# Mixer, queries, keys, values and output projection in whole float32 instead of split operands, in a decoder layer on one core

## Chip, cores and metric

One core of a Trainium2 chip runs the whole layer. The metric is the device time of one execution in microseconds, as the median of several runs; the profile is of one further execution.

## Reference

One decoder layer on x of 4 batches, 512 tokens, 128 features, in float32. Each of the three parts takes the layernorm of its input and adds its result to x. Cut to what matters:

```python
# mixer: a decaying state, here with a closed form per channel
xi = silu(x @ Win + bin_)                     # 128 -> 256
h  = h * 0.9 + xt[:, :, None] * Bp            # scan over the tokens
y  = einsum('bij,ji->bi', h, Cp) + Dp * xt
x1 = x + y @ Wout + bout                      # 256 -> 128

# cross attention, 16 heads of 8, over 154 context rows
query, key, value = q @ Wq.T + bq, c @ Wk.T + bk, c @ Wv.T + bv
attn = softmax(where(mask == 0, -1e9, query . key / sqrt(8)))
x2 = x1 + (attn . value) @ Wo.T + bo

# experts: 8, two per token, by Sinkhorn-normalised gates
scores = (x2n @ router_w.T + router_b) / max(temperature, 0.1)
gates  = sinkhorn(scores, 3);  top2 = top_k(gates, 2)
out = x2 + sum over the two of gate * ((relu(x2n @ wg) * (x2n @ wp)) @ wo)
```

## The kernel before

Activations are kept transposed, features on the 128 partitions and the 512 tokens of a batch along the free dimension, so that one product of 128 features by 512 tokens fills a bank of the accumulator memory. Where float32 precision is wanted, an operand is split into a high half (a cast to the reduced type float32r, mostly by ScalarE) and a low half (the operand minus the high half, by VectorE or GpSimd), and the helper three_pass adds three products: high by high, high by low, low by high.

The order of the work of all engines is one list, STEPS, of (step, batch, number). Each engine's program walks it and issues its own part of each step, in order, with waits on semaphores. STEPS begins with the set-up and the mixer and queries of batch 0. Then, for each batch b, it has slots: 24 units of scores whose maxima over the context VectorE takes (line 1285), then the split and transposition of the maxima, then 20 units of scores in the other layout, of which ScalarE takes the exponential (line 908) and TensorE the product with the values (lines 1713 and 1716, whole float32). Into these slots lists of positions such as QUERIES_AT, KV_AT, MIX_AT and POST_AT place the steps of other batches: the queries, keys and values of batch b+1, the mixer of batch b+2, the end of attention of batch b-1 with its norm and logits.

The steps that the text speaks of: win (x by Win, two products of 512 columns into pA and pB), exp_neg, one_plus, sigmoid and xi (the activation), xi_hi and xi_lo (its split, ScalarE and GpSimd), mix_product (xi by wscan into pA and by wskip into pB, twelve passes, lines 1635 and 1639), scan (VectorE, which closes mixT), x1, the norm ahead of attention, hi and lo (split of the transposed norm into act_hi and act_lo, lines 881 and 1242), q_product, ctx_hi and ctx_lo with kv_product, attn_hi and attn_lo with out_product (act_post, lines 918 and 1316). TensorE waits for both halves before each product; hence for instance

```python
                elif step == "win":
                    pe.wait_ge(s_hi["mix"], b + 1)
                    pe.wait_ge(s_lo["mix"], b + 1)
                    pe.wait_ge(s_winsplit, 2)
```

After the attention of batch 3 the tokens of batches 0 and 1, which GpSimd has scattered to rows sorted by expert (line 747), go through the experts in tiles of 128 rows, and batches 2 and 3 through all experts.

Of the kernel before, what the change touches and what calls it, by code (L numbers as in the profile page):

```python
# [5 lines left out]
P = 128  # L6
# [17 lines left out]
def build_decoder(nc, x, ctx_seq, mask, Win, bin_, Bp, Cp, Dp, Wout, bout, Wq, bq, Wk, bk, Wv, bv,  # L24
# [39 lines left out]
    with ExitStack() as ctx:  # L64
# [13 lines left out]
        win = [sb("win_hi", [P, INNER], F32R), sb("win_lo", [P, INNER], F32R)]  # L78
        wscan = [sb("wscan_hi", [P, HI, D], F32R), sb("wscan_lo", [P, HI, D], F32R)]
        wskip = [sb("wskip_hi", [P, HI, D], F32R), sb("wskip_lo", [P, HI, D], F32R)]  # L80
# [8 lines left out]
        proj = [sb("proj_hi", [P, 4, D], F32R), sb("proj_lo", [P, 4, D], F32R)]  # L89
# [5 lines left out]
        rwT = [sb("rwT_hi", [P, E], F32R), sb("rwT_lo", [P, E], F32R)]  # L95
        rb_row = sb("rb_row", [P, E])
# [29 lines left out]
        act_in = [sb("act_hi", [P, S], F32R), sb("act_lo", [P, S], F32R)]  # L126
        act_post = [sb("act_post_hi", [P, S], F32R), sb("act_post_lo", [P, S], F32R)]
        cT = [sb("cT_hi", [P, KEYS], F32R), sb("cT_lo", [P, KEYS], F32R)]
        cR = [sb("cR_hi", [P, 4, Q], F32R), sb("cR_lo", [P, 4, Q], F32R)]
# [9 lines left out]
        xi = [sb("xi_hi", [P, HI, S], F32R), sb("xi_lo", [P, HI, S], F32R)]  # L139
# [54 lines left out]
        def normed_of(b):  # L194
# [3 lines left out]
        res = sb("res", [P, NB, T, D])  # L198
        x3 = [sb("x3_hi", [P, 2, S], F32R), sb("x3_lo", [P, 2, S], F32R)]
# [4 lines left out]
        win_raw = setup_f[:, 0:INNER]  # L204
        wout_raw, wscan_f, wskip_f = (
            setup_f[:, INNER + i * HI * D:INNER + (i + 1) * HI * D].rearrange("p (h d) -> p h d", h=HI)
            for i in range(3))
# [7 lines left out]
        hid_hi, hid_lo = ([xi[p][:, 0, :], xi[p][:, 1, :], act_in[p][:, :]] for p in range(2))  # L215
# [13 lines left out]
        sortT = xi  # L229
# [35 lines left out]
         s_small, s_proj, s_winsplit, s_mixw, s_kones, s_seg) = (sem(n) for n in (  # L265
# [3 lines left out]
             "router_weights_step", "proj_split_step", "win_split_step",  # L269
# [3 lines left out]
        (s_ctx, s_ctxT, s_chi, s_clo, s_vps, s_ksplit, s_v, s_kscr, s_kst) = (  # L273
            sem(n) for n in ("ctx_in_ready", "ctx_transposed", "ctx_hi", "ctx_lo",
# [6 lines left out]
        s_cnT, s_cnhi, s_cnlo = (sem(n) for n in ("attn_transposed", "attn_hi_ready", "attn_lo_ready"))  # L281
        (s_win, s_eneg, s_eplus, s_lnp, s_sig, s_xi, s_xihi, s_xilo, s_mix, s_scan, s_mixT, s_mixtr, s_x1, s_x1b) = (
            sem(n) for n in ("win_product", "exp_neg_ready", "one_plus_exp", "log_ready", "sigmoid_ready", "xi_ready", "xi_hi", "xi_lo",
# [71 lines left out]
        FIRST_QUERIES_AT = [6, 9, 9, 10, 11, 12, 13, 14, 15, 16, 16, 16]  # L355
        FIRST_KV_AT = [18, 18, 20, 25, 26, 26, 26, 27]
        FIRST_MIX_AT = [7, 7, 11, 13, 13, 14, 16, 16, 16, 17, 17, 18, 18, 19, 20, 20, 20, 21, 21,
                        25, 26, 28, 31, 32, 32, 33, 33]
        LAST_AT = [3, 3, 6, 6]
        QUERIES_AT = [0, 4, 4, 4, 7, 7, 8, 9, 10, 11, 11, 11]  # L360
        KV_AT = [15, 15, 17, 25, 26, 26, 26, 27]
        MIX_AT = [0, 0, 5, 9, 9, 9, 13, 13, 13, 13, 14, 14, 15, 15, 16, 15, 15, 16, 16,
                  19, 22, 24, 26, 27, 27, 28, 28]
        POST_AT = [12, 12, 14, 25, 26, 26, 26, 29, 33, 33, 33, 35, 30]
# [9 lines left out]
        TAIL_AT = [-1, 0, 0, 1, 2, 2, 2, 4, 6, 6, 6, 12, 8]  # L374
# [14 lines left out]
        def mix_in(b):  # L389
            return [("norm_stats", b, "mix"), ("norm_scale", b, "mix"), ("norm", b, "mix"), ("norm_T", b, "mix"),  # L390
                    ("hi", b, "mix"), ("lo", b, "mix"), ("win", b, 0), ("exp_neg", b, 0), ("exp_neg", b, 1),
                    ("one_plus", b, 0), ("one_plus", b, 1), ("sigmoid", b, 0), ("sigmoid", b, 1), ("xi", b, 0),
                    ("xi", b, 1), ("xi_hi", b, 0), ("xi_lo", b, 0), ("xi_hi", b, 1), ("xi_lo", b, 1)]
# [5 lines left out]
        def queries(b):  # L399
            return [("norm", b, "att"), ("norm_T", b, "att"), ("hi", b, "att"), ("lo", b, "att"),  # L400
                    ("q_product", b, 0)] + [("q_split", b, n) for n in range(5)] + [
                ("q_park", b, 0), ("q_fetch", b, 0)]

        def keys_values(b):
            return [("ctx_T", b, 0), ("ctx_hi", b, 0), ("ctx_lo", b, 0), ("kv_product", b, 0), ("k_split", b, 0),
# [17 lines left out]
        def post(b):  # L423
            return [("attn_T", b, 0), ("attn_hi", b, 0), ("attn_lo", b, 0), ("out_product", b, 0), ("x2", b, 0),
# [5 lines left out]
        WIN, XI = m0.index(("win", 0, 0)), m0.index(("xi", 0, 0))  # L430
        STEPS = (m0[:1] + [("setup_win", 0, 0)] + m0[1:2] + [("ones", 0, 0)] + m0[2:3]
                 + [("setup_mix", 0, 0), ("mix_weights", 0, 0)] + m0[3:WIN] + [("mix_weights", 0, 1)] + m0[WIN:]
                 + [("setup_proj", 0, 0)] + kv0[:3] + o0[:2] + [("setup_mask", 0, 0)] + m1[:1] + o0[2:6] + kv0[3:5]
                 + o0[6:] + q0[:4] + kv0[5:] + q0[4:] + [("mask_T", 0, 0)] + m1[1:] + [("load_x", 0, 0)])
# [99 lines left out]
        def _(sp):  # L534
# [3 lines left out]
            sp.dma_start(win_raw, Win).then_inc(s_wwin, 16)  # L538
# [1347 lines left out]
```

## Time and profile before

| | us |
|---|---|
| median of 3 runs | 404.63 (402.04 to 404.82) |
| profiled execution: span from first to last instruction | 400.8 |
| TensorE busy | 323.2 |
| VectorE busy | 240.8 |
| ScalarE busy | 149.7 |
| GpSimd busy | 146.1 |

PE is TensorE, DVE VectorE, ACT ScalarE, POOL GpSimd, SP SyncE. L12 is line 12 of the kernel. Tiles are given as out<-in. Matmuls overlap one another, so their durations include what the next one hides; the pace of a stream is read from the starts, or from the chain of waits, where each piece stands only with what it adds. The chain of waits is followed back from the last instruction of the span, at each step to what released it; "issue" is time in which the engine waited for nothing that the profile shows. PEclk is the clock granted to TensorE as a share of the full one, 2.4 GHz; its two levels are 1 and 0.5.

### The profile page before, as it was taken

To read this page: it belongs to the slowest core of one execution; us is meant where nothing else is said; L and a number is where in the kernel's file an instruction comes from. 1 tells how busy PE (TensorE), PEld (TensorE's weight loads), DVE (VectorE), ACT (ScalarE), POOL (GpSimd) and SP (SyncE) were. 2 spreads that over 40 slices of the span, in tenths; PEclk is the share of its full clock that TensorE was granted. 3 is DMA by queue.
4 is the path that set the end of the run, shared out by engine and by line. 5 is a ranking of instruction groups with operands and counts; after the bars stand their busy time and mean duration, and the time that the engine had idled before them with its cause. 6 is when DMAs were issued, how large, how long until landed. Compare 5 with 4: busy or idle time off the path is not lost.

```text
span 400.8 us, 5634 instructions
## 1 busy us (share of the span) xinstructions
PE 323.2 (81%) x1763; PEld 208.0 (52%) x1775; DVE 240.8 (60%) x681; ACT 149.7 (37%) x298; POOL 146.1 (36%) x179
## 2 busy tenths in 40 slices
PE   1455567689988989888987689747989889899995
PEld 1343345463465634544434434335877767588883
DVE  6686375862397751895359881115456289977662
ACT  2403403506635256434533055312645422233231
POOL 7332203112022150553004037601365673665663
PEclk9985695969997899998998699955899999999999
DMA  4301710251004249143201001532101530342000
GB/s 102 83 1 49 170 41 0 61 115 38 2 1 104 61 100 284 31 110 81 74 0 55 0 19 41 156 83 53 33 24 37 189 97 16 114 156 72 5 0 26
DMA packets 31401, 26.86 MB, mean 67 GB/s; under 512 B 5856, under 2 KB 28066, under 8 KB 31157
## 3 DMA queue, kind: packets, MB, share of 16 engines
q1 hardware_dynamic: 30125, 24.40, 23.7%
q0 software_dynamic: 1248, 2.11, 1.6%
q8 instruction: 15, 0.25, 0.3%
q14 instruction: 13, 0.11, 0.1%
HBM read 19.53 MB, written 7.23 MB: 67 GB/s over the span
## 4 chain that ended last, share of the span: by engine, by line
PE 49%; DVE 22%; issue 9%; POOL 7%; DMA 6%; ACT 4%; SPq 2%; POOLq 0%; DVEq 0%; ACTq 0%
DVE nmax_mask L1285 6%; PE pC L1716 3%; PE pS L329 3%; PE pC L1713 3%; PE pS L1478 3%; POOL sort_scr L747 3%; PE pS L330 3%; PE pS L331 3%; PE pS L1481 2%; PE pS L1669 2%; PE pS L1536 2%; PE pS L1672 2%; PE pG L1453 1%; DMA q_stack<-sort_scr 1%; PE pT L1613 1%
## 5 line engine op out<-in xcount | busy, mean ns | idle before, releaser
L1285 DVE TENSOR_REDUCE nmax_mask<-pS 128x3 f32<-128x462 f32 (+1 forms) x96 | 52.7, 576 | 18.2 <-PE pS L1672 17.4
L908 ACT ACTIVATE prob<-pS 128x512 f32<-128x512 f32 x80 | 43.8, 596 | 23.8 <-PE pS L1487 13.5
L1669 PE MATMUL pS<-k_stack,q_stack 72*128 72x154 bf16 x256 | 36.4, 248 | 3.6 <-DMA q_stack<-q_scr 3.6
L785 POOL TENSOR_TENSOR xi_lo<-late,xi_hi 128x512 fp32r<-128x512 f32 x22 | 28.6, 1302 | 20.6 <-ACT xi_hi L968 20.5
L1672 PE MATMUL pS<-mbias,ident_bf 128*128 128x462 bf16 (+1 forms) x96 | 35.7, 372 | 0.0
L764 POOL DMA_INDIRECT out_scr<-expert_y,meta x23 | 22.6, 984 | 20.9 <-ACT expert_y L957 15.7
L1669 PEld LDWEIGHTS pS<-k_stack,q_stack 72*128 72x128 bf16 x256 | 21.9, 107 | 11.9 <-issue 6.0
L968 ACT CAST xi_hi<-late 128x512 fp32r<-128x512 f32 x22 | 13.7, 621 | 36.8 <-DVE late L1341 36.8
L806 POOL TENSOR_TENSOR xi_lo<-late,xi_hi 128x512 fp32r<-128x512 f32 x8 | 10.0, 1276 | 47.5 <-ACT xi_hi L895 47.5
L1666 PE MATMUL pS<-mbiasT,ident_bf 128*128 128x128 bf16 x72 | 17.7, 246 | 11.5 <-DVE nmax_mask L1285 11.4
L1478 PE MATMUL pS<-q_stack,k_stack 75*128 75x512 bf16 (+1 forms) x64 | 24.6, 384 | 2.3 <-ACT prob L908 1.3
L1306 DVE RECIPROCAL rz<-pG 128x16 f32<-128x16 f32 x16 | 4.1, 255 | 32.7 <-PE pG L1453 32.6
L1341 DVE TENSOR_TENSOR late<-late,pS 128x512 f32<-128x512 f32 x32 | 22.0, 687 | 1.9 <-POOL xi_lo L785 0.2
L1481 PE MATMUL pS<-mbiasT,ident_bf 128*128 128x512 bf16 x59 | 22.4, 380 | 0.0
L915 ACT COPY ctxg<-pC 128x512 f32<-128x512 f32 x16 | 9.4, 585 | 27.9 <-PE pC L1716 27.9
L1666 PEld LDWEIGHTS pS<-mbiasT,ident_bf 128*128 128x128 bf16 x72 | 7.8, 109 | 21.6 <-DVE nmax_mask L1285 18.2
L1713 PE MATMUL pC<-prob,v_rem 128*128 128x512 f32 x32 | 18.2, 653 | 0.4 <-ACT prob L908 0.4
L1716 PE MATMUL pC<-prob,v_main 128*32 128x512 f32 x128 | 18.0, 637 | 0.0
L747 POOL DMA_INDIRECT sort_scr<-late,pick_row x16 | 15.9, 991 | 4.6 <-issue 4.6
L773 POOL TENSOR_TENSOR wgp_lo<-wgp_raw,wgp_hi 128x512 fp32r<-128x512 f32 x8 | 10.2, 1292 | 19.8 <-ACT wgp_hi L855 19.8
L1335 DVE SCALAR_TENSOR_TENSOR late<-pA,prob 128x512 f32<-128x512 f32 x16 | 11.0, 688 | 9.1 <-PE pA L331 9.1
L790 POOL TENSOR_SCALAR ffn_veps<-ffn_mv 128x4 f32<-128x4 f32 x4 | 0.9, 226 | 41.3 <-DVE ffn_mv L1220 41.3
(397 smaller groups left out, 839.9 us busy)
## 6 DMA issues: line engine op xcount, KB each, us to landing
prob<-w_scr SPq DMA_DIRECT2D x16, 256.0 KB, 3.4
q_stack<-q_scr SPq DMA_DIRECT2D x9, 384.0 KB
q_scr<-q_parts SPq DMA_DIRECT2D x12, 128.0 KB, 2.4
k_stack<-k_scr SPq DMA_DIRECT2D x36, 40.0 KB
sort_scr<-blank SPq DMA_DIRECT2D x5, 258.0 KB, 8.6
q_stack<-sort_scr SPq DMA_DIRECT2D x5, 258.0 KB, 2.8
res<-in_x_dram SPq DMA_DIRECT2D x4, 256.0 KB, 5.0
wgp_raw<-in_L_ffn_wg_dram SPq DMA_DIRECT2D x1, 1024.0 KB, 8.0
```

What stands on the lines that cost most here:

```text
L747: pool.indirect_dma_start(out=sort_scr[:, :], out_offset=bass.IndirectOffsetOnAxis(ap=pick_row[k][:, blk:blk + 1], axis=0), in_=ext[:, k, ...
L764: pool.indirect_dma_start(out=out_scr[:, :], out_offset=bass.IndirectOffsetOnAxis(ap=meta[:, j:j + 1].bitcast(I32), axis=0), in_=expert_y[ ...
L785: pool.tensor_tensor(hid_lo[u % NHID], hid[:, u % 2, :], f32(hid_hi[u % NHID]), ALU.subtract).then_inc(s_hidlo, 1)
L908: act.activation(prob[:, (NSB * b + n) % NBUF, :], score_bank(b, NSA + n)[:, :], ACT.Exp).then_inc(s_exp, 1)
L1285: dve.tensor_reduce(nmax[:, qt, hs[0]:hs[-1] + 1], score_bank(b, n)[:, 0:len(hs) * KEYS].rearrange("p (h k) -> p h k", k=KEYS), AX.X, ALU. ...
L1478: pe.matmul(dst[:, :], k_stack[b % 2][0:rows, 4 * g + j, 0:K0], q_stack[b % 2][0:rows, 4 * g + j, :], start=True, stop=False, skip_group_c ...
L1481: return pe.matmul(dst[:, :], ident_bf[:, :], bias[:, :], start=False, stop=whole, skip_group_check=True)
L1666: pe.matmul(dst[:, 0:P], ident_bf[:, :], mbiasT[:, 0:P], start=True, stop=True, skip_group_check=True)
L1669: pe.matmul(dst[:, i * KEYS:(i + 1) * KEYS], q_stack[b % 2][0:STACK, h, qt * P:(qt + 1) * P], k_stack[b % 2][0:STACK, h, 0:KEYS], start=(i ...
L1672: pe.matmul(dst[:, 0:len(hs) * KEYS].rearrange("p (h k) -> p h k", k=KEYS), ident_bf[:, :], mbias[:, qt, :].unsqueeze(1).broadcast_to([P, ...
L1713: pe.matmul(pC[:, :], v_rem[:, b % 2, n, :, :].rearrange("p j v -> p (j v)"), prob[:, u0 % NBUF, :], start=True, stop=False, skip_group_ch ...
L1716: last = pe.matmul(pC[Q * j:Q * (j + 1), :], v_main[:, b % 2, 4 * n + j, :], prob[:, (u0 + 1 + j) % NBUF, :], start=False, stop=True, skip ...
```

## The change

Nine pairs of tiles (win, wscan, wskip, proj, act, act_post, cT, cR and xi) become single float32 tiles; xi itself is read where VectorE writes it. Win is loaded straight into its tile. The steps lo (for mix and att), xi_hi, xi_lo, ctx_lo and attn_lo go from STEPS, with their positions in the slot lists; the others keep theirs. Each three_pass of these products becomes one float32 matmul. The logits of batches 0 and 1 (the sorted ones) use a float32 copy x3_f of the transposed norm and rwT_f; those of batches 2 and 3 keep the split, as their experts need it. The tiles of the old pairs that the experts borrow get names of their own (sortT, third). Waits on the low halves become waits on the copies; the reuse of xi's memory now waits for mix_product. The core of the diff:

```diff
-            return [("norm", b, "att"), ("norm_T", b, "att"), ("hi", b, "att"), ("lo", b, "att"),
+            return [("norm", b, "att"), ("norm_T", b, "att"), ("hi", b, "att"),
                     ("q_product", b, 0)] + [("q_split", b, n) for n in range(5)] + [
...
-            sp.dma_start(win_raw, Win).then_inc(s_wwin, 16)
+            sp.dma_start(win[:, :], Win).then_inc(s_wwin, 16)
...
-                elif step == "xi_lo":
-
-                    pool.wait_ge(s_xihi, HI * b + n + 1)
-                    pool.tensor_tensor(xi[1][:, n, :], xi_f[:, n, :], f32(xi[0][:, n, :]), ALU.subtract
-                                       ).then_inc(s_xilo, 1)
...
-                    last.then_inc(s_bc, 1)
-                elif step == "mix_weights":
-
-                    dve.wait_ge(s_bc, 3)
-                    dve.tensor_copy(wskip[0][:, :, :], wskip_f)
-                    dve.tensor_copy(wscan[0][:, :, :], wscan_f).then_inc(s_bc, 1)
-                    dve.wait_ge(s_bc, 4)
-                    dve.tensor_tensor(wskip[1][:, :, :], wskip_f, f32(wskip[0][:, :, :]), ALU.subtract)
-                    dve.tensor_tensor(wscan[1][:, :, :], wscan_f, f32(wscan[0][:, :, :]), ALU.subtract
-                                      ).then_inc(s_mixw, 1)
...
                     if b == 0:
-                        dve.wait_ge(s_xilo, HI * NB)
-                        dve.wait_ge(s_xihi, HI * NB)
+                        dve.wait_ge(s_mix, 2 * NB)
...
                     if b > 0:
-                        dve.wait_ge(s_xilo, HI * b)
+                        dve.wait_ge(s_mix, 2 * b)
...
-                    three_pass(pe, pG[:, KCOL], proj[0][:, 1, :], proj[1][:, 1, :], cT[0][:, :], cT[1][:, :])
+                    pe.matmul(pG[:, KCOL], proj[:, 1, :], cT[:, :], start=True, stop=True, skip_group_check=True)
...
                     pe.wait_ge(s_hi["mix"], b + 1)
-                    pe.wait_ge(s_lo["mix"], b + 1)
-                    pe.wait_ge(s_winsplit, 2)
...
-                        three_pass(pe, pAB[h][:, :], win[0][:, cols], win[1][:, cols], act_in[0][:, :],
-                                   act_in[1][:, :]).then_inc(s_win, 1)
+                        pe.matmul(pAB[h][:, :], win[:, cols], act_in[:, :], start=True, stop=True,
+                                  skip_group_check=True).then_inc(s_win, 1)
...
-                        pe.wait_ge(s_xihi, HI * b + h + 1)
-                        for i in range(2):
-                            pe.matmul(dst[:, :], w[i][:, h, :], xi[0][:, h, :], start=(h == 0 and i == 0), stop=False,
-                                      skip_group_check=True)
-                    for h in range(HI):
-                        pe.wait_ge(s_xilo, HI * b + h + 1)
-                        last = pe.matmul(dst[:, :], w[0][:, h, :], xi[1][:, h, :], start=False, stop=(h == HI - 1),
+                        pe.wait_ge(s_xi, HI * b + h + 1)
+                        last = pe.matmul(dst[:, :], w[:, h, :], xi_f[:, h, :], start=(h == 0), stop=(h == HI - 1),
                                          skip_group_check=True)
...
-                        last = three_pass(pe, pC[:, toks], act_post[0][:, toks], act_post[1][:, toks],
-                                          proj[0][:, 3, :], proj[1][:, 3, :], start=(t == 0))
+                        last = pe.matmul(pC[:, toks], act_post[:, toks], proj[:, 3, :], start=(t == 0), stop=True,
+                                         skip_group_check=True)
```

## Rows read from the trace of the kernel before

**Rows 1.** Busy time of TensorE over the span, its share and instructions.
```profile
PE 323.2 (81%) x1763; PEld 208.0 (52%) x1775; DVE 240.8 (60%) x681; ACT 149.7 (37%) x298; POOL 146.1 (36%) x179
```

**Rows 2.** Stages: length, busy PE, PEld, DVE, ACT, POOL (instructions), PEclk, DMA, GB/s.
```profile
47.20:80.60 33.40, 24.45 (x146) 16.41 (x148) 23.69 (x58) 10.37 (x22) 8.75 (x13) 0.80 0.21 49
80.60:89.90 9.30, 8.45 (x32) 6.09 (x30) 5.46 (x19) 0.61 (x2) 0.88 (x1) 0.63 0.58 122
89.90:107.80 17.90, 17.53 (x99) 7.07 (x100) 3.85 (x16) 12.47 (x24) 2.93 (x5) 1.00 0.08 22
107.80:134.00 26.20, 23.03 (x155) 14.80 (x154) 20.66 (x49) 10.41 (x22) 5.46 (x16) 0.87 0.28 61
...
159.90:178.50 18.60, 15.70 (x133) 9.19 (x132) 16.67 (x36) 7.54 (x17) 10.03 (x8) 1.00 0.29 62
```

**Rows 3.** Chain of waits: start, us, what; paces of TensorE's products at both clocks.
```profile
13.47 0.43 PE pA L330
...
73.41 0.24 PE pA L330
...
93.97 0.86 PE pC L1713 x2
...
135.68 0.11 PE pC L330
...
188.29 1.71 PE pC L1713 x2
...
272.39 0.21 PE pC L330
...
287.39 0.97 PE pS L1536 x8
```

**Rows 4.** Chain of waits in the first 48 us.
```profile
8.69 4.01 issue
...
15.17 0.44 PE pB L331
...
19.33 2.53 POOL xi_lo L806 x2
...
25.14 0.76 DVE mixT L1263
...
33.23 0.70 DVE act_lo L1242
```

**Rows 5.** Instructions in order of time, 7 to 26 us: VectorE, GpSimd, ScalarE.
```profile
9.69 2.32 DVE L1158 TENSOR_SCALAR ctxg<-ctxg,bc 128x128 f32<-128x128 f32 x2
...
18.72 0.75 DVE L1254 SCALAR_TENSOR_TENSOR late<-pB,bin_sb,late 128x512 f32<-128x512 f32 x1 [0.43 <-ACT late L892]
...
22.86 0.85 DVE L1217 BATCH_NORM_STATS2 mix_stats<-res 128x6 f32<-128x128 f32 x4
...
7.38 4.97 POOL L718 MEMSET k_stack<- 11x2464 bf16 x4
...
15.64 0.69 ACT L885 ACTIVATE late<-pB,nbin 128x512 f32<-128x512 f32 x1 [0.59 <-PE pB L331]
```

**Rows 6.** Chain of waits in batches 0 to 2 and at the start of the experts.
```profile
71.99 0.95 issue
...
85.07 1.81 PE pA L1635 x4
...
112.51 0.69 DVE act_lo L1242
...
126.50 1.22 PE pA L1635 x2
...
173.91 0.60 DVE act_post_lo L1316
...
271.49 0.45 issue
```

**Rows 7.** The page's costliest groups: GpSimd's scatters; busy, mean ns, idle before.
```profile
L747 POOL DMA_INDIRECT sort_scr<-late,pick_row x16 | 15.9, 991 | 4.6 <-issue 4.6
```

More of the change, by code:

```diff
@@ L125, in build_decoder @@
         xn_post = sb("xn_post", [P, T, D])
[L126 to L129, printed above, removed]
+        act_in = sb("act_in", [P, S])
+        third = [sb("hid2_hi", [P, S], F32R), sb("hid2_lo", [P, S], F32R)]
+        act_post = sb("act_post", [P, S])
+        cT = sb("cT", [P, KEYS])
+        cR = sb("cR", [P, 4, Q])
         k_f = sb("k_f", [P, KEYS])
@@ L138, in build_decoder @@
         xi_f = late[:, HALF:HALF + HI * S].rearrange("p (h n) -> p h n", h=HI)
-        xi = [sb("xi_hi", [P, HI, S], F32R), sb("xi_lo", [P, HI, S], F32R)]
+        sortT = [sb("sortT_hi", [P, HI, S], F32R), sb("sortT_lo", [P, HI, S], F32R)]
         mixT = sb("mixT", [P, S])
@@ L203, in build_decoder @@
         setup_f = ctxg[:, :, :].rearrange("p h n -> p (h n)")
[L204 to L207, printed above, removed]
+        wout_raw = setup_f[:, 0:HI * D].rearrange("p (h d) -> p h d", h=HI)
         proj_raw = x2
@@ L214, in build_decoder @@
         hid = xi_f
-        hid_hi, hid_lo = ([xi[p][:, 0, :], xi[p][:, 1, :], act_in[p][:, :]] for p in range(2))
+        hid_hi, hid_lo = ([sortT[p][:, 0, :], sortT[p][:, 1, :], third[p][:, :]] for p in range(2))
         woP = [q_stack[0][:, p * E:(p + 1) * E, :].rearrange("p a n -> p (a n)").bitcast(F32R) for p in range(2)]
@@ L390, in mix_in @@
             return [("norm_stats", b, "mix"), ("norm_scale", b, "mix"), ("norm", b, "mix"), ("norm_T", b, "mix"),
-                    ("hi", b, "mix"), ("lo", b, "mix"), ("win", b, 0), ("exp_neg", b, 0), ("exp_neg", b, 1),
+                    ("hi", b, "mix"), ("win", b, 0), ("exp_neg", b, 0), ("exp_neg", b, 1),
                     ("one_plus", b, 0), ("one_plus", b, 1), ("sigmoid", b, 0), ("sigmoid", b, 1), ("xi", b, 0),
-                    ("xi", b, 1), ("xi_hi", b, 0), ("xi_lo", b, 0), ("xi_hi", b, 1), ("xi_lo", b, 1)]
+                    ("xi", b, 1)]
         def mix_out(b):
@@ L834, in _ @@
             for step, b, n in STEPS:
-                if step == "setup_win":
+                if step == "setup_bias":
                     act.wait_ge(s_wwin, 32)
-                    act.copy(win[0][:, :], win_raw).then_inc(s_winsplit, 1)
                     act.mul(nbin[:, :], bin_sb[:, :], -1.0).then_inc(s_const, 1)
@@ L892, in _ @@
                     act.activation(sig[:, n, :], sig[:, n, :], ACT.Exp, scale=-1.0).then_inc(s_sig, 1)
-                elif step == "xi_hi":
-                    act.wait_ge(s_xi, HI * b + n + 1)
-                    act.copy(xi[0][:, n, :], xi_f[:, n, :]).then_inc(s_xihi, 1)
                 elif step == "max_rows":
@@ L1149, in _ @@
                                       ).then_inc(s_bc, 1)
-                elif step == "mix_weights" and n == 0:
+                elif step == "mix_weights":
                     dve.wait_ge(s_bc, 1)
@@ L1755, in _ @@
                         toks = [half[:, b % 2, t * P:(t + 1) * P] for half in x3]
+                        if b < DENSE0:
+                            last = pe.matmul(pLogit[b][:, t * E:(t + 1) * E], x3_f[:, t * P:(t + 1) * P], rwT_f[:, :],
+                                             start=(t == 0), stop=True, skip_group_check=True)
+                            continue
                         last = three_pass(pe, pLogit[b][:, t * E:(t + 1) * E], toks[0], toks[1], rwT[0][:, :],
```

163 lines of the change are left out of this document (71 added, 92 removed).

## Prediction

> **What bounds the kernel now.** I read the busy line first, then the stages, then the chain that ended last. TensorE is busy for four fifths of the span [rows 1], but the share is a mean over stages with different limits [rows 2]. Each of the four batches of attention is a stretch in which VectorE takes row maxima (107.8 to 134.0 for batch 1, 159.9 to 178.5 for batch 2) and then one in which ScalarE takes exponentials (89.9 to 107.8 for batch 0). In the latter TensorE has 17.53 busy of 17.90 us: it is the bound there. In the former neither engine fills the stretch for batch 0 (24.45 and 23.69 of 33.4 us), and VectorE nearly does for batch 2 (16.67 of 18.6). The first 47.2 us are one chain of latencies, up to the first scores. From 233.7 to 255.5 sixteen scatters of GpSimd at 0.99 us each [rows 7], with 0.3 between them, set the pace. After that the experts run, which the change leaves alone.
>
> **Prices.** A product of 512 columns now takes three passes at 0.24 us each at the full clock, 0.43 at the half one; the whole float32 product of 512 columns that the kernel already has (probabilities by values) takes 0.86 and 1.71, as two instructions [rows 3]. So the exchange costs 0.86 - 0.70 = 0.16 us full, 1.71 - 1.28 = 0.43 half, each time. There are 28 such products: per batch two of win, four of mix_product, one for the queries. With 128 columns it goes the other way: a pass is 0.11 full, 0.21 half, and four whole float32 products, eight instructions, take 0.97, that is 0.24 each against 0.33 to 0.37 [rows 3]. The half-clock price of these is shown nowhere in a row of this shape; between 0.97 (unchanged) and 1.94 (doubled) for four I take 1.94, since the pass beside it doubled.
> What goes with the split is 0.6 to 0.7 us of VectorE for each low half, 0.6 of ScalarE and 1.27 of GpSimd for each half of xi. What matters is where the chain has these.
>
> **The start, 0 to 47.2.** TensorE stands still for 4.01 us from 8.69, when ScalarE's copy act_hi is done, to 12.70 [rows 4]. The wait is for act_lo, which stands in VectorE's queue behind four multiplications of weights, the last two 2.32 us together instead of some 0.5 because GpSimd is filling k_stack at the same time [rows 5]. The change takes act_lo away, so win can start at 8.7. Its two products at the half price are 3.42, with 0.34 of fill as now, so their end is at 12.5 where it was 15.61: 3.1 us earlier. VectorE is free at 12.0, in time for the first addition of one. The sigmoid chain behind it has its old length: ScalarE's second exponential started at 15.64 and the second xi ended 3.83 us later, at 19.47 [rows 5]; now 16.35. Then the casts and the two xi_lo on GpSimd, 2.53 us [rows 4], are gone, but the four products of mix_product cost more. At the half price the first pair, begun under the first xi at 15.2, ends at 18.6 and the second at 22.0, where the addition that closes mixT starts at 25.14 now: 3.1 earlier. At the full price VectorE is late instead: mask bias and statistics of batch 1 (2.3 us of its queue between 21.64 and 23.91, of which the statistics' row stands in [rows 5]) follow xi, then the scan of 1.2, and mixT closes at 19.85, 5.3 earlier. I take 4.0. Further on, act_lo of the queries goes (0.70 and 0.13 of latency [rows 4]) and the query product costs 0.43 more: -0.4 (-0.3 to -1.2, the last if the clock is full by then). The start together: **-4.4** (-3.4 to -6.5).
>
> **Batch 0, 47.2 to 107.8.** Here TensorE pays. The chain shows its products here at mixed clocks (0.80 and 0.63 in the two stretches [rows 2]): mix_product of batch 1 +0.85 and +0.32, the queries +0.43, win +0.32, mix_product of batch 2 (1.81 us for four passes [rows 6]) +1.5: +3.4. Against it, the wait of 0.95 at 71.99 for act_lo [rows 6] goes, one of 0.5 ahead of the queries, 0.4 of VectorE for the low context, and nine passes of keys and values at 0.21 become six instructions at 0.24 (-0.45): -2.3. Net **+1.1**; -1.5 if the clock is full where it is half now, +3.0 if the waits are filled by something else. From 89.9 on nothing changes.
>
> **Batch 1, to 138.7.** Four things on the chain go: act_lo 0.69 [rows 6] and 0.60, act_post_lo 0.68, xi_hi 0.63, together 2.6. The twelve passes of mix_product at 126.50 and 130.74 take 4.75 us; as four whole products they take 6.84 at the half price, +2.1, and 3.44 at the full one; since the passes run between both I take +1.7. Twelve passes of the output projection (1.5) become 0.97: -0.5. **-1.4** (0 to -3.0). The float32 win and query products here lie beside a VectorE that is late, so they cost nothing until TensorE's idle 3.17 us [rows 2] are used up; beyond that each is paid in full.
>
> **Batches 2 and 3.** In 159.9 to 178.5 the chain has act_lo 0.61, act_post_lo 0.60 [rows 6] and the low context 0.40: 1.6, and one query product more on an engine that is idle for 2.9: **-1.4** (-0.6 to -1.8). In 206 to 230 only act_post_lo goes: **-0.4** (0 to -1.0). In the exponential stretches the low halves of the normed rows of batches 0 and 1 go, 0.69 each, hardly on the chain: **-0.2** (0 to -0.8).
>
> **The end.** At 271.49 TensorE waits 0.45 us for act_post_lo [rows 6], and then twelve half-clock passes take 2.79 on the chain, where I put 1.94: **-1.2** (0 to -1.6). The experts and their routing keep their split.
>
> **What could turn against it.** The new waits cost nothing by their places: the first normed rows overwrite xi, so they now wait for the last mix_product (done by 133.1, the rows are written at 143); xi of a batch waits for the mix_product of the batch before it, a whole stretch earlier. SyncE's queue is passed by no step. One load more is no load: Win lands in its own tile by the same transfer.
>
> A pass of 128 columns at 0.11 full [rows 3] raises the question of whether a float32 product counts four of them. The Trainium skill (FP8 and Floating Point Precision, TensorE Precision Notes) says that true FP32 takes four passes through the array, one for each pair of halves. Counted in passes at today's price, the output projection of batch 1 would go up by 0.4 and not down by 0.5, and by rival (e) below the time would be 400.1 instead of 396.7; the row of the eight instructions speaks against that.
>
> **The sum.** -4.4 + 1.1 - 1.4 - 1.4 - 0.4 - 0.2 - 1.2 = -7.9. The profiled span is 400.8, 3.8 us below the median of the runs, 404.63; I take these 3.8 as what lies around it: 392.9 in the trace, **396.7** in the runs. The ends add up to -16.2 and -1.0: 388.4 and 403.6.
>
> **Rivals.**
> (a) The clock. Float32 products keep TensorE busy for longer in the stretches granted 0.63 to 0.87, and fewer gaps separate them. If these rise to full, the start, batch 0 and batch 1 come out at their low ends: 404.6 - 6.5 - 1.5 - 3.0 - 3.2 for the rest, near **390**. Against it: the gaps ahead of the products (on maxima and on the norm) remain.
> (b) VectorE's relief is hidden. The maxima wait for scores, and TensorE takes the time that VectorE gives: only the start (-4.4) and the end (-1.2) stay, with batch 0 at +3.0: **402.0**. For it: both engines are idle for some 9 us in batch 0's stretch. Against it: the chain has VectorE's queue without a break from 112 to 126 and from 165 to 178.
> (c) Slower: TensorE becomes the bound of the stretches of the maxima at half clock. Its 21 products of batches 1 to 3 there cost 0.43 each, +9.0, no gap closes for them, and the start keeps 3.4: **410**. It decides from the point at which the additions in batch 1's stretch, seven at 0.43 = 3.0, use up the 3.17 us of idle TensorE; it is just short of it even with no time given back.
> (d) The change doesn't free the start: win at 8.7 is held by something else that the wait of 4.01 us covers. Then the start gives 1.0 at most: **400.1**. Against it, the product reads only act_hi and Win, and Win was already being split some 4 us before.
> (e) Float32 products of 128 columns cost four of today's passes: sixteen passes of 0.11 for the output projection of batch 1 (+0.4 in place of -0.5), sixteen of 0.21 at the end (+0.6 in place of -0.85), twelve of 0.21 for keys and values (+0.6 in place of -0.45), 3.4 in all: **400.1**. The row of 0.97 for four is the same shape and speaks against it. The page named above is the reason to ask.
>
> **How the numbers follow.** Forecast 0.60, (a) 0.13, (b) 0.13, (c) 0.05, (d) 0.06, (e) 0.03. A measurement of this kernel tells some 1% from no change (the three runs lie 0.7% apart), that is 400.6 and 408.7. Faster by more: nearly all of the forecast, (a), and half of (d) and (e): 0.75. Slower by more: (c), 0.05. Within: 0.20. The bounds of the costs, 388.4 to 403.6, take in all but (c) and little else, and so are the range.
>
> **What would show it.** In the new profile: the first win at 8.7 instead of 12.7; the first maximum near 42.8 instead of 48.0; act_lo, act_post_lo, cT_lo and xi_lo of line 806 gone; products of win and mix_product as pairs of 0.86 or 1.71; batch 1's stretch of maxima shorter by over 1 us, batch 2's by about 1.4; the scatters at the same pace; the output projection's last one at 1.9 or less. It is wrong if TensorE fills the stretches of the maxima, if the start gains less than 3, or if the granted clock in batch 0 falls.

## The result and the profile after

| | before | after |
|---|---|---|
| median, us | 403.36 (402.04 to 404.82, 4 runs) | 389.52 (387.20 to 391.63, 4 runs) |
| span of the profiled execution, us | 400.8 | 389.9 |

The ratio is 0.9656, with a 95% interval of 0.9593 to 0.9719: faster by 3.4%, or 13.8 us, where 7.9 were forecast. The time lies in the range given, near its fast end. The sum came that near by luck: set beside the table below, its terms err by 9.4 us in one direction and 6.4 in the other.

The profiled execution of after took 391.63, the longest of its four; 1.7 us lie around its span. The gap of 7.2 us to the forecast of 396.7 has three parts: the sum of the terms was 3.0 too small (-7.9 against the -10.9 that the two spans show), the base was 2.1 too high (3.8 us put around the span where 1.7 are), and the median of after lies 2.1 below its profiled run.

The busy line of after, beside [rows 1]: TensorE 2.7 us less, VectorE 12.3, ScalarE 4.7, GpSimd 10.3.

```profile
PE 320.5 (82%) x1699; PEld 193.9 (50%) x1711; DVE 228.5 (59%) x653; ACT 145.0 (37%) x290; POOL 135.8 (35%) x170
```

The same stages as in [rows 2], with the rest of batches 1 and 2 (columns: stretch, length, busy time of TensorE, weight loads, VectorE, ScalarE, GpSimd, granted clock, DMA share, GB/s). The stretches of the maxima are the first, fourth and seventh.

```profile
43.70:74.70 31.00, 24.29 (x134) 13.49 (x135) 21.76 (x53) 8.69 (x18) 4.63 (x9) 0.78 0.19 43
74.70:83.90 9.20, 9.14 (x25) 4.33 (x24) 5.14 (x19) 0.60 (x2) 0.00 (x0) 0.65 0.64 134
83.90:101.80 17.90, 17.53 (x99) 7.04 (x100) 3.85 (x16) 12.47 (x24) 2.92 (x5) 1.00 0.07 21
101.80:123.20 21.40, 20.42 (x148) 12.03 (x147) 18.57 (x45) 9.20 (x20) 2.94 (x14) 1.00 0.26 59
123.20:127.20 4.00, 3.98 (x29) 2.73 (x28) 3.83 (x10) 0.60 (x2) 0.00 (x0) 1.00 0.45 97
127.20:151.30 24.10, 21.08 (x107) 8.63 (x108) 7.67 (x37) 13.36 (x25) 6.30 (x11) 0.86 0.71 167
151.30:168.10 16.80, 15.44 (x132) 9.16 (x131) 15.18 (x32) 7.53 (x17) 9.02 (x8) 1.00 0.13 33
168.10:172.60 4.50, 3.49 (x24) 2.33 (x24) 2.74 (x8) 0.58 (x1) 1.11 (x1) 1.00 0.75 141
172.60:199.40 26.80, 20.70 (x112) 9.15 (x112) 8.62 (x41) 13.69 (x27) 3.41 (x6) 0.87 0.30 61
```

Where the time went, from the first and last maximum of each batch in the two traces (the rest of a batch runs from its last maximum to the first of the next, for batch 3 to the last exponential). The last lines are kernels of the experiments below. Each line is one trace, and traces of the same instructions differ by up to some 1.6 us in one stage (last section).

| us | start | batch 0 | batch 1, maxima | batch 1, rest | batch 2, maxima | batch 2, rest | batch 3 | end |
|---|---|---|---|---|---|---|---|---|
| before | 48.02 | 59.78 | 26.18 | 25.95 | 18.59 | 27.48 | 49.48 | 145.30 |
| after | 43.72 | 58.11 | 21.33 | 28.16 | 16.81 | 31.34 | 48.53 | 141.90 |
| difference | -4.31 | -1.67 | -4.85 | +2.21 | -1.78 | +3.86 | -0.96 | -3.40 |
| alone_act | 45.08 | 57.70 | 23.63 | 27.55 | 17.81 | 26.11 | 47.61 | 146.32 |
| alone_xi | 47.22 | 59.91 | 23.14 | 27.55 | 18.59 | 28.71 | 47.78 | 145.53 |
| alone_ctx | 48.45 | 58.68 | 23.99 | 26.90 | 17.60 | 27.90 | 49.60 | 142.08 |
| act_ctx | 45.22 | 57.47 | 22.75 | 27.97 | 16.81 | 29.94 | 49.66 | 141.15 |
| spare_dve | 43.66 | 57.89 | 23.24 | 26.95 | 20.66 | 26.09 | 49.13 | 141.27 |
| wait_spare | 48.39 | 60.19 | 23.24 | 26.96 | 20.67 | 26.10 | 49.17 | 141.04 |
| before_late | 48.11 | 59.22 | 24.49 | 27.60 | 18.59 | 25.57 | 48.73 | 143.98 |
| late_fetch | 43.56 | 56.95 | 21.33 | 26.93 | 17.15 | 25.61 | 48.14 | 142.53 |
| late_x1 | 43.32 | 56.81 | 21.33 | 23.58 | 19.62 | 25.62 | 48.20 | 140.49 |
| late_spare | 43.40 | 58.56 | 23.24 | 26.97 | 18.89 | 26.92 | 49.61 | 141.94 |

The start is as forecast. The chain of waits of after, beside [rows 4] (columns: start, duration, what): no 4 us of issue ahead of win, no second half of xi. The copy act_in ends at 8.74 and win starts at 8.78; the row that closes mixT starts at 21.02 where it was 25.14.

```profile
8.14 0.60 ACT act_in L873
8.74 0.04 issue
8.78 2.08 PE pA L1580 x2
10.86 1.72 PE pB L1580 x2
...
21.02 0.76 DVE mixT L1226
```

What was not in the forecast is that nearly all that the maxima of batches 1 and 2 saved was handed back right behind them (6.1 of 6.6 us, by the table). For batch 1 this rests on the one trace of before, and most of it goes when another is set beside it (below). In batch 2 the chain of after shows by what: SyncE issues the three rows of maxima (mT), and the last lands 8.01 us later. In the chain of before the same piece takes 4.46.

```profile
170.50 0.59 ACT mT L890
...
172.33 8.01 DMA q_stack<-mT
```

The order of time on SyncE's queue tells why, first after, then before. The fetch of the next batch's queries, three transfers of 384 KB, is issued 3.24 us ahead of the rows of maxima in after and 4.68 ahead in before (its own start less that of the next row). The maxima and their split now end sooner behind the fetch, and the rows meet more of it.

```profile
167.87 2.43 SPq L680 DMA_DIRECT2D q_stack<-q_scr  x3
171.11 1.81 SPq L643 DMA_DIRECT2D q_stack<-mT  x3
```

```profile
175.93 1.14 SPq L682 DMA_DIRECT2D q_stack<-q_scr  x3
180.61 1.81 SPq L645 DMA_DIRECT2D q_stack<-mT  x3
```

### The profile page after: what moved, and what is told of

It is laid out like the page before. It is cut to its first block, busy times and chain, and to the rows that moved or that the text cites. A ratio compares the mean times of both kernels' runs of the same rounds, so it can differ in the third digit from the quotient of the medians.

```text
span 389.9 us, 5452 instructions
## 1 busy us (share of the span) xinstructions
PE 320.5 (82%) x1699; PEld 193.9 (50%) x1711; DVE 228.5 (59%) x653; ACT 145.0 (37%) x290; POOL 135.8 (35%) x170
## 3 DMA queue, kind: packets, MB, share of 16 engines
q0 software_dynamic: 1248, 2.11, 1.7%
## 4 chain that ended last, share of the span: by engine, by line
PE 50%; DVE 23%; DMA 8%; issue 7%; POOL 7%; ACT 3%; SPq 1%; POOLq 0%; DVEq 0%; ACTq 0%
DVE nmax_mask L1248 7%; PE pC L1663 3%; PE pC L1660 3%; PE pS L1437 3%; PE pA L1587 3%; PE pS L328 3%; PE pS L1440 3%; POOL sort_scr L744 3%; PE pS L329 2%; PE pS L330 2%; PE pS L1616 2%; PE pS L1495 2%; PE pS L1619 2%; DMA q_stack<-mT 2%; PE pB L1587 2%
## 5 line engine op out<-in xcount | busy, mean ns | idle before, releaser
L782 POOL TENSOR_TENSOR sortT_lo<-late,sortT_hi 128x512 fp32r<-128x512 f32 x22 | 28.6, 1302 | 20.4 <-ACT sortT_hi L957 20.3
L1616 PEld LDWEIGHTS pS<-k_stack,q_stack 72*128 72x128 bf16 x256 | 21.8, 106 | 16.5 <-issue 10.3
L761 POOL DMA_INDIRECT out_scr<-expert_y,meta x23 | 22.6, 983 | 19.9 <-ACT expert_y L946 13.7
L1437 PE MATMUL pS<-q_stack,k_stack 75*128 75x512 bf16 (+1 forms) x64 | 25.8, 402 | 2.4 <-ACT prob L897 1.2
L957 ACT CAST sortT_hi<-late 128x512 fp32r<-128x512 f32 x22 | 13.6, 620 | 36.1 <-DVE late L1300 36.1
L787 POOL TENSOR_SCALAR att_veps<-att_mv 128x4 f32<-128x4 f32 x4 | 0.9, 227 | 69.2 <-DVE att_mv L1188 69.2
L1437 PEld LDWEIGHTS pS<-q_stack,k_stack 75*128 75x128 bf16 (+1 forms) x64 | 6.6, 103 | 18.7 <-issue 13.1
```

The lines of the kernel that those rows point to most:

```text
L761: pool.indirect_dma_start(out=out_scr[:, :], out_offset=bass.IndirectOffsetOnAxis(ap=meta[:, j:j + 1].bitcast(I32), axis=0), in_=expert_y[ ...
L782: pool.tensor_tensor(hid_lo[u % NHID], hid[:, u % 2, :], f32(hid_hi[u % NHID]), ALU.subtract).then_inc(s_hidlo, 1)
L1437: pe.matmul(dst[:, :], k_stack[b % 2][0:rows, 4 * g + j, 0:K0], q_stack[b % 2][0:rows, 4 * g + j, :], start=True, stop=False, skip_group_c ...
L1616: pe.matmul(dst[:, i * KEYS:(i + 1) * KEYS], q_stack[b % 2][0:STACK, h, qt * P:(qt + 1) * P], k_stack[b % 2][0:STACK, h, 0:KEYS], start=(i ...
```

## The experiments

Two theories stood against each other. Theory 1: the chain of every batch ran through the low halves, so TensorE gains by not waiting for them, and pays for its dearer products only where it is on the chain. The rival: VectorE, ScalarE and GpSimd are relieved of work, and the waits are beside the point. All ratios are to the kernel before on the same chip; the brackets are 95% intervals.

**Parts alone.** Three kernels take the kernel before and make one group of products whole.

alone_act: win and the queries, with act_lo gone.

```diff
-                        three_pass(pe, pAB[h][:, :], win[0][:, cols], win[1][:, cols], act_in[0][:, :],
-                                   act_in[1][:, :]).then_inc(s_win, 1)
+                        pe.matmul(pAB[h][:, :], win[:, cols], act_f, start=True, stop=True,
+                                  skip_group_check=True).then_inc(s_win, 1)
```

> The kernel before with one part of the change: only win and the query product are whole float32 (act_lo goes, the split of Win too); xi, mix_product, context, keys, values, output projection and logits keep their split. Theory 1 (the forecast's: halves leave the chain, each float32 product of 512 columns costs TensorE 0.16 us at the full clock and 0.43 at the half one wherever the chain has it): start -3.5, batch 0 -0.75, batch 1 -1.3, batch 2 -0.6, together -6.2, ratio 0.985. Rival 2 (the products' price is not paid, they lie beside waits): -7.5, ratio 0.981. Both give about the same here; the part counts as a term of the sum.

Measured: 393.33 us (391.25 to 394.40), 0.9786 [0.9694, 0.9878]. Both expectations lie in the interval, so it doesn't choose between them; the part is a gain, as both had it. Start and batch 0 give 5.0 us by the table.

alone_xi: mix_product, with both halves of xi gone.

```diff
-                            pe.matmul(dst[:, :], w[i][:, h, :], xi[0][:, h, :], start=(h == 0 and i == 0), stop=False,
...
+                        last = pe.matmul(dst[:, :], w[:, h, :], xi_f[:, h, :], start=(h == 0), stop=(h == HI - 1),
```

> The kernel before with one part of the change: only mix_product is whole float32 (xi_hi, xi_lo and the split of wscan and wskip go). Theory 1: start -0.9, batch 0 +2.7, batch 1 +1.1, together +2.9 us, ratio 1.007. Rival 2 (the price of the products is not paid, or a higher granted clock gives it back): -2.5 us or more, ratio 0.994 or less. Rival 3 (interaction: the products pay off only together with the other parts): near 1.000 here, and the three parts do not add up to the whole.

Measured: 401.92 us (400.49 to 403.68), 1.0008 [0.9913, 1.0103]. All three expectations lie in the interval. The stretches speak against theory 1's prices: batch 0, where I had priced mix_product at +2.67, is 0.13 longer.

alone_ctx: keys and values, output projection, logits of batches 0 and 1.

```diff
-                        last = three_pass(pe, pC[:, toks], act_post[0][:, toks], act_post[1][:, toks],
-                                          proj[0][:, 3, :], proj[1][:, 3, :], start=(t == 0))
+                        last = pe.matmul(pC[:, toks], act_post[:, toks], proj_f[:, 3, :], start=(t == 0), stop=True,
```

> The kernel before with one part of the change: only keys, values, output projection and the logits of batches 0 and 1 are whole float32 (cT_lo, cR_lo, act_post_lo, two x_lo go). Theory 1: -4.8 us, ratio 0.988 (of it -1.2 in the stretch after 260 us, and -0.5 for each output projection). Rival (e) of the forecast (a float32 product of 128 columns costs four of today's passes): -1.4, ratio 0.997.

Measured: 398.30 us (396.94 to 400.42), 0.9921 [0.9825, 1.0016], which takes in both expectations. The end takes 142.08 instead of 145.30: nearly the whole gain of the end comes with this group.

**What a pass costs: four_pass.** The kernel before with a fourth product, low by low, in the 28 products of 512 columns.

```diff
+            eng.matmul(out_ap, lhs_lo, rhs_lo, start=False, stop=False, skip_group_check=True)
+            return eng.matmul(out_ap, lhs_lo, rhs_hi, start=False, stop=True, skip_group_check=True)
```

> The kernel before with a fourth pass, low by low, on the 28 products of 512 columns (win, mix_product, queries); nothing else changes, no wait is added. It prices TensorE's side alone. Theory 1: each extra pass is 0.24 or 0.43 us, on the chain in the start (5), batch 0 (11) and four in batch 1, together +6.5 us, ratio 1.016. Rival 2: +1 us or less, ratio 1.002 at most; if more passes raise the granted clock, even below 1.

Measured: 407.04 us (405.35 to 408.49), 1.0132 [1.0036, 1.0229]: theory 1's 1.016 lies inside, rival 2's 1.002 at most outside. Passes are paid: batch 0 is 62.73 instead of 59.78, the start 50.33 instead of 48.02. The maxima of batch 2 are unchanged (18.60): there TensorE has room.

**VectorE's time put back, nobody waiting: spare_dve.** The kernel after, with a subtraction of the old size and place for each low half of act, act_post and the context, into a tile that nobody reads.

```diff
+                    ("hi", b, "mix"), ("spare", b, "mix"), ("win", b, 0), ("exp_neg", b, 0), ("exp_neg", b, 1),
...
+                        last = dve.tensor_tensor(spare[:, c0:c1], decay[:, c0:c1], decay[:, c0:c1], ALU.subtract)
```

> The changed kernel with VectorE's occupation put back: at the places of act_lo, cT_lo, cR_lo and act_post_lo VectorE subtracts a constant tile from itself into a spare tile that nobody waits for or reads (the same elements, some 0.69 and 0.56 us). It tells VectorE's time from the latency ahead of the products. Theory 1 (VectorE's queue is on the chain): start +0.7, batch 0 +1.0, batch 1 +2.0, batch 2 +1.6, batch 3 and the end +0.7, together +6 us over the changed kernel, ratio to before 0.981. Rival (it was the wait of TensorE that cost): +1 us, ratio 0.968.

Measured: 390.76 us (390.61 to 392.08), 0.9703 [0.9621, 0.9785]. By the total VectorE's time looks worth next to nothing. The stretches say otherwise: the maxima of batch 1 are 1.9 us longer than in after and those of batch 2 3.9, and what hides it is the rest of batch 2, 26.09 instead of 31.34. Slower maxima let the rows of maxima come later behind the fetch, and they wait less. So this run does not settle it; late_spare below does. (Part of the 3.9 is the spare form itself, which reads one tile twice where the old one read the accumulator and the high half: the two small subtractions of the context took 1.76 us together, beside a subtraction of GpSimd, against 0.40 for those of before.)

**TensorE waiting as well: wait_spare.** The same kernel, and TensorE waits for the spare work ahead of win, queries, keys and values and output projection.

```diff
                 elif step == "win":
                     pe.wait_ge(s_hi["mix"], b + 1)
+                    pe.wait_ge(s_spare, spare_no[b, "mix"])
```

> The kernel after, with the subtractions of the low halves put back on VectorE as spare work (as in spare_dve), and now TensorE waits for the spare work ahead of win, the query product, keys and values and the output projection; its products stay whole float32. Theory 1 (what the change saves outside xi is TensorE's wait for VectorE, not VectorE's time): most of the gain of these three groups comes back, the first maximum stands near 46 instead of 43.7, the 53 us from 12 us behind the last exponential are granted about 0.86 instead of 0.95, and the ratio to the kernel before is 0.984 (0.978 to 0.992). Rival (fewer and longer instructions on TensorE, or a clock that rises for another reason): no more than 0.975, with the clock at the end still at 0.95.

Measured: 396.61 us (394.32 to 398.22), 0.9849 [0.9788, 0.9911], the total that theory 1 had. The waits alone cost 6.9 us of span (395.8 against 388.9), all of it in the start (+4.73) and batch 0 (+2.30). From batch 1 on the two kernels agree within 0.25 us in every stretch: there the wait was never what counted. Two expectations of theory 1 failed. The first maximum stands at 48.39 and not near 46: the wait weighs more in the start than I had put. And the end stays at 141.04 with its 53 us granted 0.95, the rival's figure, although the wait of 0.45 us is back ahead of the output projection. Its rows in this kernel:

```profile
270.30 0.45 issue
270.75 1.54 PE pC L1703 x8
```

**One pass: one_pass.** The kernel after with each of these products as a single float32r product, so with reduced precision: it leaves the correction by low halves out.

```diff
-        win = sb("win", [P, INNER])
+        win = sb("win", [P, INNER], F32R)
```

> The changed kernel with the products in one float32r pass each (no low halves at all, so win, mix_product, queries, keys, values and output projection are of reduced precision): it prices what the float32 products still cost. Each product of 512 columns is 0.24 us instead of 0.86, at half clock 0.43 instead of 1.71. Theory 1: the ones on the chain (start 5, batch 0 11, batch 1 four) take 14 us off, ratio to before 0.931. Rival 2 (they lie beside waits): 5 us or less, ratio 0.953 or more; with a clock that falls because TensorE is less busy, near 0.966.

Measured: 383.37 us (383.16 to 385.27), 0.9525 [0.9441, 0.9608]. Theory 1's 14 us (0.931) failed; rival 2's 0.953 or more is reached by the interval. The whole float32 products cost some 6 us, most of it in the start (40.84) and batch 0 (54.42). In the maxima of batch 2 they cost nothing (16.81 in both).

**The fetch moved: late_fetch.** The kernel after, with the fetch of the queries in slot 26, behind the rows of maxima.

```diff
-        QUERIES_AT = [0, 4, 4, 7, 7, 8, 9, 10, 11, 11, 11]
+        QUERIES_AT = [0, 4, 4, 7, 7, 8, 9, 10, 11, 11, 26]
```

> The changed kernel with the fetches of the query stacks of batches 2 and 3 moved on SyncE's queue from slot 11 to behind the three rows of maxima (slot 26). In the changed kernel these rows land 8.0 us after their last issue in batch 2, against 4.5 before, right behind 1.15 MB of query stack. Theory (the rows wait behind the stack in the DMA engines): the wait falls under 3 us and batch 2 is 4 us shorter, ratio to before 0.957. Rival (the stack then arrives late for the next batch's scores, or the wait is hidden by something else): no gain, 0.966.

Measured: 383.61 us (383.01 to 384.06), 0.9511 [0.9432, 0.9590]: faster than both kernels, some 6 us below after. The rest of batch 2 is 25.61 instead of 31.34. On SyncE's queue of this kernel the rows of maxima now stand ahead of the fetch. They land 2.2 us after the issue of the last, and a row of maxima is no longer in the chain of batch 2.

```profile
168.89 1.81 SPq L643 DMA_DIRECT2D q_stack<-mT  x3
170.81 1.29 SPq L680 DMA_DIRECT2D q_stack<-q_scr  x3
```

**The same move on the kernel before: before_late.**

```diff
-        QUERIES_AT = [0, 4, 4, 4, 7, 7, 8, 9, 10, 11, 11, 11]
+        QUERIES_AT = [0, 4, 4, 4, 7, 7, 8, 9, 10, 11, 11, 26]
```

> The kernel before, with the fetch of the next batch's queries (1.15 MB, three transfers) issued in slot 26 instead of slot 11 of batches 1 and 2, behind the three rows of maxima. Theory 1 (the rows of maxima stood behind the fetch in the kernel before too, 4.46 us instead of some 2.2): batch 2 shorter by some 2 us, ratio 0.994 (0.990 to 0.998). Rival (in the kernel before the exponentials waited for something else): 1.000, or above if the queries of batch 3 then come too late for the first scores.

Measured: 399.65 us (398.33 to 401.52), 0.9962 [0.9929, 0.9995]. The rest of batch 2 is 1.91 shorter, as expected; over the whole kernel the interval all but touches 1. The collision was there before the change; the change made it 4 us dearer by arriving earlier.

**Two groups: act_ctx.** Both the edits of alone_act and alone_ctx, without xi.

> The kernel before with all of the change but xi: mix_product and the split of xi stay as they were. If the three groups add up, 0.9786 x 0.9921 = 0.971 (0.966 to 0.975), so that xi is worth nothing to half a per cent. Rival (the relief of ScalarE and GpSimd by xi's split counts once the waits of TensorE are gone): 0.978 or more, since then xi carries part of the whole change's 0.9656.

Measured: 393.63 us (391.71 to 395.88), 0.9797 [0.9736, 0.9858]: not the 0.971 of parts that add up, but the rival's 0.978 or more. The rival's reason isn't shown by that; the table shows another: this kernel's batch 2 has the short maxima of after (16.81) and pays behind them (29.94), while alone_act has 26.11 there. These 3.8 us are about what is missing (0.9797 less 0.9709 of 403 us, 3.5). Against the whole change the spans differ by 1.1 us only (391.0 and 389.9), the medians by 4.1; how much the part of xi is worth beside the others, between these two, stays open.

**VectorE's queue in batch 1: late_x1.** late_fetch, with x1 and its statistics behind the norm of the experts.

```diff
-                  19, 22, 24, 26, 27, 27, 28, 28]
+                  19, 22, 24, 26, 30, 30, 31, 31]
```

> late_fetch, with x1 and its statistics (1.57 us of VectorE) in slots 30 and 31 instead of 27 and 28, behind the norm of the experts that TensorE's queue stands at in the first exponentials of batch 1. Theory 1 (what batch 1 gave back is TensorE standing behind that norm): batch 1's stretch of exponentials shorter by some 1.5 us, and the clock there higher; ratio 0.947 (0.943 to 0.951). Rival (the order of VectorE's queue in that stretch doesn't matter, since it is late by its whole length): 0.951, as late_fetch.

Measured: 382.68 us (380.74 to 385.22), 0.9535 [0.9476, 0.9595], not to be told from late_fetch. Yet the mechanism is there: the rest of batch 1 falls from 26.93 to 23.58, at full clock.

```profile
125.50:145.00 19.50, 18.50 (x109) 7.82 (x108) 8.52 (x37) 13.15 (x25) 6.36 (x11) 1.00 0.64 154
```

The maxima of batch 2 then take 2.5 us longer. The chain of this kernel names the next late thing: ScalarE's copy of the context (ctxg) stands behind the first split of the experts' weights, and that waits for their load.

```profile
139.72 10.55 DMA wgp_raw<-in_L_ffn_wp_dram
150.27 0.02 issue
150.29 0.02 ACT wgp_hi L847
150.32 0.50 issue
150.82 0.59 ACT ctxg L904
```

**VectorE's time without the collision: late_spare.** late_fetch with the spare work of act and act_post.

> late_fetch with the low halves of act and act_post put back on VectorE as spare work that nobody waits for (some 0.6 us each, one per batch and product; the low context stays out, since its spare form took 1.76 us beside GpSimd in spare_dve). With the fetch moved, the stretch of the maxima no longer changes how long the rows of maxima wait. Theory 1 (in batches 1 and 2 the maxima are bound by VectorE's queue, and spare_dve hid this behind a shorter wait for the fetch): the maxima of batch 1 take 22.6 to 23.2 us instead of 21.3, those of batch 2 18.3 to 19.0 instead of 17.1, the start and batch 0 stay as in late_fetch, and the exponentials too; 2.5 to 4 us in all, ratio 0.959. Rival (VectorE's time is worth nothing, only TensorE's wait was): the stretches within 0.3 us of late_fetch's, ratio 0.951.

Measured: 388.80 us (387.19 to 391.42), 0.9662 [0.9619, 0.9705]. The maxima of batch 1 take 23.24 and those of batch 2 18.89, where theory 1 named 22.6 to 23.2 and 18.3 to 19.0; the rival's 0.951 is refuted. The start and the maxima of batch 0 (31.64, 31.42 in late_fetch) don't move. So the relief of VectorE is worth 1.9 and 1.7 us in the two stretches that its queue sets (in the second the granted clock is lower too, 0.91 against 1.00). The total is dearer than expected by some 3 us, which lie in the rests of batches 0 and 2 and in batch 3 (26.92 against 25.53, 26.92 against 25.61, 49.61 against 48.14). In all three the granted clock is lower in this trace: 0.89 against 0.94, 0.94 against 1.00, and 0.93 against 1.00 in the rest of batch 3. Why it is lower was not tested.

## Why the prediction was right and wrong

**Right.** Win at 8.78 (8.7 forecast); its two products done at 12.58 (12.5); mixT closing 4.1 earlier (4.0); the start -4.31 (-4.4). The sign "first maximum near 42.8" was reckoned from 47.2 and not from the first maximum at 48.02, from which -4.4 gives 43.6; it came at 43.72. That what counts in the start is TensorE's wait, and not VectorE's time, is shown by two runs: 43.66 with the work back (spare_dve), 48.39 with the wait as well (wait_spare). The 4.0 was right by luck: it is a value between the two clocks, and the four products of mix_product took 5.55 (15.40 to 20.94), between 6.84 and 3.44, as the clock rose among them. The price of a product of 512 columns, 1.71 at the half clock and 0.86 at the full one, held, and the maxima of batch 2 gave 1.78 (1.4). That the low halves stood in VectorE's chain in batches 1 and 2 is shown by late_spare. Rivals (b), (c) and (d) are refuted: batch 0 fell, the maxima of batches 1 to 3 shrank, and win was held by act_lo alone.

**Rival (e)** falls too. Keys and values take 1.67 us at the half clock in six instructions where nine passes took 2.11 (the chain of before, 82.96 up to the row at 85.07 in [rows 6]), and the output projection at the end 1.52 in eight, with the clock rising inside, where twelve took 2.79 at the half one.

```profile
77.22 0.81 PE pG L1548 x2
78.04 0.43 PE pG L1549 x2
78.46 0.43 PE pG L1550 x2
...
264.35 1.52 PE pC L1688 x8
```

At the half clock a whole product of 512 columns takes four times a single pass of 512 (1.71 against 0.43), a product of 128 columns twice a pass of 128 (0.43 against 0.21). The Trainium skill (FP8 and Floating Point Precision, TensorE Precision Notes) says that true FP32 takes four passes through the array; the rows agree for 512 columns, and for 128 the rows decide: two. The short pass is what is dear there, by more than its columns: in after the passes of the logits that keep their split, with 8 columns each, start 0.11 us apart at the full clock (287.01 to 287.90), just as those of 128 columns do in [rows 3]. The split pays that three times.

**Batch 0 is the step that failed: +1.1 forecast, -1.67 measured.** Two terms were mis-sized. The second mix_product, in the gap before the exponentials, was put at +1.5. In after it takes 4.64 us where it took 4.43 (the first piece in [rows 6]), so +0.2: the clock rises to full inside it. TensorE comes into it without a break from 74.76 on.

```profile
78.89 2.92 PE pA L1587 x4
81.81 1.72 PE pB L1587 x4
```

The first one cost +1.03, near its price (+1.17). The other term is win of batch 2. I took the wait of 0.95 off and added 0.32, -0.6 in all; but its 2.59 us (wait and six passes) left the chain altogether. Behind the query product the chain is now VectorE's queue up to 70.3, and win lies beside it:

```profile
61.87 1.71 PE pA L1598 x2
...
64.94 0.74 DVE q_f L1241
65.68 0.54 DVE nmax_mask L1248
```

The size of the miss is known less well than its sign. In late_fetch and late_x1, with the same instructions up to there, batch 0 takes 56.95 and 56.81, in before_late 59.22: the change takes off 1.1 to 3.0 us.

**Batch 1, maxima: -1.4 forecast, -4.85 measured.** The mis-sized term is again mix_product: +1.7, a value between the clocks. The four products ran at the full one, 1.75 and 1.72 instead of 4.75, so -1.3: 3.0 of the 3.45 missing. So rival (a) came true here, with a granted clock of 1.00 instead of 0.87 over the stretch, and at the end, but not in the start and in batch 0 (0.78 where 0.80 was). Part of the 0.87 was this one trace of before: before_late, which only moves the fetch out of that stretch, has it at 0.93 in 24.49 us, 1.7 less. That the time came out at rival (a)'s 390 does not confirm it: in two of its three stages the clock did not rise.

```profile
117.87 1.75 PE pA L1587 x4
...
120.60 1.72 PE pB L1587 x4
```

**The exponential stretches: -0.2 forecast, +2.2 and +3.9 in batches 1 and 2.** No step asked what the earlier end of the maxima would meet. In batch 2 it is the fetch, shown by late_fetch: 3.6 of the 3.9 are the longer landing. In batch 1 TensorE stands behind the norm of the experts, which starts 9.0 us behind the last maximum (9.1 in before): VectorE's queue there has its old length. Then its products of probabilities and values run at the half clock, 1.71 and 1.86 us instead of 0.86 and 1.00. Late_x1 shows that the order of VectorE's queue sets this stretch: with the norm earlier it takes 23.58 at full clock.

```profile
132.14 1.01 DVE late L1201 x4
133.20 1.11 PE pG L1412 x4
134.31 1.71 PE pC L1660 x2
136.02 1.86 PE pC L1663 x8
```

But the change did not bring the half clock there. In before_late, with split operands, the same two pieces take 1.71 and 1.56, and the rest of batch 1 takes 27.60, much nearer to after (28.16) than to before (25.95); four_pass has 27.30. Among the kernels with the norm in its old place only the trace of before had the full clock all through. The two kernels with split operands, first before, then before_late, without the first 4.7 and 4.8 us of the stretch (the last three columns are granted clock, DMA share, GB/s):

```profile
138.70:159.90 21.20, 18.79 (x111) 8.28 (x112) 7.84 (x34) 13.17 (x25) 6.31 (x11) 1.00 0.72 178
```

```profile
136.60:159.40 22.80, 20.59 (x113) 8.67 (x112) 7.81 (x33) 13.14 (x25) 6.31 (x11) 0.93 0.75 191
```

So of the +2.2 some 0.6 are left against before_late, and of the -4.85 ahead of it -3.2. The two stretches of batch 1 together are known better: 52.1 in before and in before_late, 49.5 in after, 2.6 less.

**The end: -1.2 forecast, -3.40 measured.** The wait that I took off (0.45) is worth nothing, by wait_spare. The five kernels traced with whole output projection and no move of the fetch have an end of 141.0 to 142.1 us (one_pass, with a single pass, 142.6), the four with the split one 145.3 to 146.3. Behind the whole product the clock rises at once and stays: three passes of the expert at 0.24 each follow it in after, while in before they take 0.43 to 0.53, at 274.73, and the pace is that of the full clock only from 283.1 on.

```profile
265.87 0.24 PE pS L328
266.11 0.23 PE pS L329
266.34 0.24 PE pS L330
```

Why the clock rises there is not shown. Before_late, with the split product, had it at full from 269.5 too, lost it again, and has an end of 143.98.

**The base.** 3.8 us around the span came from setting one profiled execution against a median; 1.7 would have been right, and 394.6 the forecast with the same terms.

## What to carry to other kernels

A chain that gets shorter arrives earlier at everything behind it: before counting a gain, list the transfers and queue entries that stand just ahead of the first thing the shorter chain needs, and move what isn't needed yet behind it (here one number in a list, worth 6 us). To tell a wait from the work waited for, put the work back with nobody waiting, then add the wait, and read both by stretches, since totals can hide two effects of opposite sign. Where a product's clock is open, give both prices as cases; a value in the middle was right by luck in the start, and wrong by 3.0 us in batch 1.

## What the runs showed of the hardware

- A small transfer behind a big one: the rows of maxima land 8.0 us after the last issue when the fetch of 1.15 MB was issued 3.24 us ahead of the first, 4.5 us with 4.68 ahead, 3.6 with 5.46 (spare_dve), and 2.2 when the fetch is behind. In batch 1 they land in 2.2 too, with the fetch 7.9 us ahead of them in after and 10.3 in before: there it gets in nobody's way.
- The same instructions have two times. The rest of batch 3 takes 25.07 us in before, 25.08 in after and 25.04 in alone_ctx, but 23.44 in alone_act, 23.45 in alone_xi, four_pass and late_fetch and 23.45 in before_late, with a granted clock of 0.93 in the first group and 1.00 in the second. So a stage of one trace is known to no better than some 1.6 us, and differences below that need the runs. The stretch in after and in late_fetch:

```profile
222.90:248.00 25.10, 22.82 (x120) 9.43 (x121) 10.24 (x46) 13.54 (x25) 15.68 (x17) 0.93 0.11 35
```

```profile
216.20:239.70 23.50, 21.30 (x123) 9.26 (x120) 10.31 (x47) 13.55 (x25) 14.55 (x15) 1.00 0.11 34
```

- VectorE's cast of the maxima to m_parts (128x64) took 1.10 us in batch 2 of after, while a subtraction of GpSimd (wgp_lo, to 169.21) ran, and 0.20 in before, where it came as that subtraction ended. A shift of 10 us in the chain moved it into the other engine's way. In all fourteen traces the cast lasts about as long as it overlaps such a subtraction: 0.51 us with 0.46 of overlap, 0.79 with 0.73, 1.10 with 1.05, and 0.17 to 0.20 with none or 0.06.
